# LayerNorm's shift: from VectorE to GpSimd, in both stages of a hybrid block

**Trace summary.** The page is one execution under the profiler, slowest core; times in us unless marked ns, Lnnn a source line. Parts: engine busy times, 40 slices in busy tenths (PEclk is TensorE's granted clock), DMA queues, the critical chain, the costliest instruction groups (busy, mean ns, idle before and its releaser), DMA issues. The chain is left out here.

```text
span 3058.3 us, 38562 instructions
## 1 busy us (share of the span) xinstructions
PE 2721.7 (89%) x13124; PEld 2079.4 (68%) x13124; DVE 2407.7 (79%) x2650; ACT 1544.2 (50%) x2421; POOL 1832.0 (60%) x968
## 2 busy tenths in 40 slices
PE   3699999999998778899999999999999999999978
PEld 3577778778777535676766766766767667667666
DVE  4888888888888158797887887887888878878892
ACT  3121221221221256667577577676676775775761
POOL 0323323323333058787787787787877877877890
PEclk7799999999999789999999999999999999999989
DMA  3000000000000111021020110210210211102100
GB/s 123 7 15 15 27 14 14 27 14 14 27 14 7 42 62 56 8 77 53 25 77 26 52 57 22 77 57 22 77 56 22 77 41 37 56 22 69 56 15 14
DMA packets 58223, 120.13 MB, mean 39 GB/s; under 512 B 8001, under 2 KB 35650, under 8 KB 58050
## 3 DMA queue, kind: packets, MB, share of 16 engines
q1 hardware_dynamic: 54336, 117.88, 11.1%
q10 hardware_dynamic: 3714, 0.05, 0.1%
HBM read 100.62 MB, written 17.30 MB: 39 GB/s over the span
## 5 line engine op out<-in xcount | busy, mean ns | idle before, releaser
L1513 POOL TENSOR_TENSOR drive<-b_all,du 128x1024 f32<-128x1024 f32 x512 | 1237.1, 2431 | 290.6 <-DVE state L1560 287.2
L1560 DVE TENSOR_TENSOR_SCAN state<-pd,drive 128x1024 f32<-128x1024 f32 x512 | 1157.5, 2279 | 243.7 <-ACT pd L1382 106.6
L1382 ACT ACTIVATE pd<-delta,a_neg 128x511 f32<-128x511 f32 x1024 | 659.2, 680 | 248.9 <-DVE state L1560 248.4
L1049 PE MATMUL py<-ident,state 128*128 128x128 f32 x4096 | 531.1, 280 | 116.5 <-DVE state L1560 87.5
L1049 PEld LDWEIGHTS py<-ident,state 128*128 128x128 f32 x4096 | 476.8, 144 | 226.2 <-DVE state L1560 117.4
L735 POOL TENSOR_TENSOR prod<-prod 128x512 f32<-128x512 f32 x128 | 237.1, 1877 | 479.4 <-DVE prod L809 479.4
L1216 PE MATMUL pm<-xh,w_dt 128*128 128x512 f32 x512 | 232.9, 599 | 30.8 <-ACT xh L1415 30.8
L696 ACT COPY quarters_in<-pc 128x512 f32<-128x512 f32 x64 | 37.4, 585 | 410.9 <-PE pc L544 410.9
L1186 PE MATMUL pm<-m_hidden,tap_diag 128*128 128x512 f32 x512 | 227.8, 593 | 0.8 <-ACT xh L1410 0.8
L1216 PEld LDWEIGHTS pm<-xh,w_dt 128*128 128x128 f32 x512 | 95.3, 192 | 134.3 <-issue 131.9
L1334 PE MATMUL pm<-wd,m_hidden 128*128 128x256 f32 x768 | 181.4, 396 | 1.1 <-DVE m_hidden L1604 1.1
(11 more groups left out here) (171 smaller groups left out, 4879.5 us busy)
## 6 DMA issues: line engine op xcount, KB each, us to landing
b_all<-b_mid SPq DMA_DIRECT2D x128, 512.0 KB, 6.1
x_in<-in_L_attn_a_x SPq DMA_DIRECT2D x16, 512.0 KB, 3.9
x_mid<-x_res SPq DMA_DIRECT2D x16, 512.0 KB, 2.8
x_front<-x_mid SPq DMA_DIRECT2D x16, 512.0 KB, 4.5
x_back<-x_mid SPq DMA_DIRECT2D x16, 512.0 KB, 4.2
out_x<-x_back SPq DMA_DIRECT2D x16, 512.0 KB, 3.2
filt<-in_L_attn_a_filter_time SPq DMA_DIRECT2D x1, 1024.0 KB, 12.7
w_in<-in_L_attn_b_W_in SPq DMA_DIRECT2D x1, 1024.0 KB, 14.3
```

Of the source, the lines that this page charges most:

```text
L1049: mm = nc.tensor.matmul(ps_y[:, t * P:(t + 1) * P], state[u % STATES][:, j, t * P:(t + 1) * P], ident[:], start=(g == 0 and j == 0 and t = ...
L1382: e = nc.scalar.activation(decay[u % 2][:, j, 1:], delta[:, k, 1:], ACT.Exp, scale=a_neg[:, k, n:n + 1])
L1513: nc.gpsimd.tensor_tensor(drive[u % DRIVES][:], b_all[:, g * GN:(g + 1) * GN, :], du[:, k, :].unsqueeze(1).to_broadcast([P, GN, L]), ALU.m ...
L1560: nc.vector.tensor_tensor_scan(state[u % STATES][:].rearrange("p g n -> p (g n)"), decay[u % 2][:].rearrange("p g n -> p (g n)"), drive[u ...
```

**Timings so far.**

| | before |
|---|---|
| time, median of 3 runs | 3059.56 us (3059.52 to 3061.78) |
| profiled execution, its own time | 3060.14 us |
| its span | 3058.3 us |
| granted TensorE clock, mean | 0.957 |
| busy: TensorE matmul | 2721.7 us (89%) |
| busy: VectorE | 2407.7 us (79%) |
| busy: GpSimd | 1832.0 us (60%) |
| busy: ScalarE | 1544.2 us (50%) |
| scan, 512 x on VectorE | 1157.5 us, mean 2279 ns |
| drive, 512 x on GpSimd | 1237.1 us, mean 2431 ns |
| idle of GpSimd before the drives, ended by the scan | 287.2 us |

**Computes.**

```python
def _layernorm(x, axis=-1, eps=1e-05):
    m = jnp.mean(x, axis=axis, keepdims=True)
    v = jnp.var(x, axis=axis, keepdims=True)
    return (x - m) / jnp.sqrt(v + eps)
...
    x = x + _L0_attn_a_ref(_layernorm(x, axis=-1), ...)   # long convolution, by DFT
    x = x + _L0_ffn_ref(_layernorm(x, axis=-1), ...)      # gated FFN
    x = x + _L0_attn_b_ref(_layernorm(x, axis=-1), ...)   # selective scan
    x = x + _L0_ffn_ref(_layernorm(x, axis=-1), ...)      # gated FFN
```

**Change tried.** The mean is now stored negated (-0.5 instead of 0.5 as the factor on the sum of the two halves' means). GpSimd, after the power, waits for its own result and multiplies it by minus the mean into the shift. VectorE's shift is gone, and its slot in the tables is no longer read.

```diff
@@ merge_moments, both stages
-            nc.vector.tensor_scalar(moments[:, :, 0:1], merged[:, :, 0:1], 0.5, None, ALU.mult).then_inc(done, 1)
+            nc.vector.tensor_scalar(moments[:, :, 0:1], merged[:, :, 0:1], -0.5, None, ALU.mult).then_inc(done, 1)
...
-        def row_scale(moments):
-
-            return nc.gpsimd.tensor_tensor(moments[:, :, 2:3], moments[:, :, 1:2], neg_half[:].unsqueeze(2), ALU.pow)
+        def scale_and_shift(pool, moments, shift, scaled, shifted, count):
+
+            nc.gpsimd.tensor_tensor(moments[:, :, 2:3], moments[:, :, 1:2], neg_half[:].unsqueeze(2), ALU.pow).then_inc(scaled, 1)
+            pool.wait_ge(scaled, count + 1)
+            nc.gpsimd.tensor_tensor(shift, moments[:, :, 0:1], moments[:, :, 2:3], ALU.mult).then_inc(shifted, 1)
@@ stage 1 (stage 2 the same, without [p])
                 def ln_scale(b, p, w):
                     pool.wait_ge(ln_moments[w], b * 6 + 6)
-                    row_scale(moments[p][:, w]).then_inc(ln_rstd[w], 1)
+                    scale_and_shift(pool, moments[p][:, w], shift[p][:, w], ln_rstd[w], ln_shifted[w], b)
...
-                def ln_shift(b, p, w):
-                    dve.wait_ge(ln_rstd[w], b + 1)
-                    nc.vector.scalar_tensor_tensor(shift[p][:, w], moments[p][:, w, :, 0:1], -1.0, moments[p][:, w, :, 2:3],
-                                                   ALU.mult, ALU.mult).then_inc(ln_shifted[w], 1)
...
-                        if s == DVE1_AT["shift"][w]:
-                            ln_shift(b, p, w)
```

More of the change, by code:

```diff
@@ L1517, in ln_scale @@
                     pool.wait_ge(ln_moments[w], b * 6 + 6)
-                    row_scale(moments[:, w]).then_inc(ln_rstd[w], 1)
+                    scale_and_shift(pool, moments[:, w], shift[:, w], ln_rstd[w], ln_shifted[w], b)
                 def softplus_fix(b, k):
@@ L1568, in ln_moment @@
                     merge_moments(dve, stats[:, w], merged[:, w], moments[:, w], ln_moments[w], b * 6)
[L1570 to L1573, removed]
                 def zero_pads(b):
@@ L1624, in part @@
                         ln_moment(b, x_back[p], 1)
-                    if s == DVE_AT["shift1"]:
-                        ln_shift(b, 1)
                     if s == DVE_AT["moment0"]:
@@ L1629, in part @@
                         ln_moment(b, x_front, 0)
-                    if s == DVE_AT["shift0"]:
-                        ln_shift(b, 0)
                     if s == DVE_AT["pads"]:
```

**Effect.** Faster: a run takes 0.77% less time than it did.

| | before | after |
|---|---|---|
| time, median | 3060.38 us (3059.52 to 3061.78, 4 runs) | 3037.03 us (3033.19 to 3040.52, 4 runs) |
| ratio, 95% interval | | 0.9923 [0.9906, 0.994] |
| span of the profiled execution | 3058.3 us | 3038.2 us (its own time 3039.96 us) |
| granted TensorE clock, mean | 0.957 | 0.960 |
| scan, 512 x on VectorE | 1157.5 us | 1157.1 us |

The kernel is 23.35 us (0.8%) faster.

A forecast was written before the change was run, and what follows sets the result against it. In the second stage the scan (VectorE), drive (GpSimd) and decays (ScalarE) were taken to pace each other, TensorE's sums following the scan. Sum: 3059.6 - 29 + 1 = 3031 us, range 3020 to 3046.

The forecast's parts named there:

- The hold: Second stage: VectorE's shift, inputs in SBUF, waits until GpSimd's running instruction ends; one shown takes 2.23 us.
- The number of held shifts: Second stage: about 13 of its 32 shifts are held, from an excess of 27.2 us over 0.14 us each.
- The saving on a held one: Second stage: the scan can start at about 2187.6, what waits for it some 2.1 us sooner; 27.2 us in all.
- The saving on free shifts: Second stage: a free shift costs VectorE 0.08 us, times 32, removed on top of the 27.2 us.
- The loss in the first stage: First stage, second norm: GpSimd's multiply may start ScalarE 0.1 us later, 16 times, about 1.5 us lost.
- The way to slower: VectorE holds GpSimd's multiply, 0.7 us before TensorE 16 times in first stage; second stage's gain lost; about 3068 us; slower 0.04.

**Why the prediction was right, and where it was off.**

**The cause.** The second stage's first shift in each sequence, 4 columns and 0.14 us when free, stood in VectorE's order where GpSimd was in a pair of drives; it started 0.15 us after the second of them had begun (2187.56 against 2187.41). Both its inputs are in SBUF, and it did not end until that drive ended: 2.23 us, 13 times in the 16 sequences, with the next scan behind it and TensorE behind the scan. The change took it out of that place. With only this one shift put back on VectorE the kernel took 3061.13 us, 0.9999 of before (0.999 to 1.0009). With the shift still on VectorE but issued directly behind the previous scan, before GpSimd's drive began, it took 3034.29 us, 0.9906 of before. With a useless two-input operation of two columns added at the old place it was held for 2.22 us again and the time was 3062.43 us; with a one-input operation there it took 0.15 us and the time was 3034.27 us (one run each). That is shown, not only argued. That both inputs must be in SBUF is borne out by one opcode in the changed kernel's trace: with both in SBUF it took up to 2.21 us on four columns, with one in PSUM at most 0.43 us on 256, also inside a drive. The Trainium skill has the rule on its page "SBUF — State Buffer", section "Who interferes with whom": a VectorE instruction with two SBUF inputs and a GpSimd instruction that reads SBUF contend for a shared pair of ports, which is an exclusive lock: the first keeps it for its whole instruction and the other is blocked. These traces agree: the held operations end within 0.03 us of the running drive's end.

**The hold was read rightly before the run**, from one row of the timeline (a 2.23 us shift that ended with GpSimd's drive) and from the sum over all shifts of the stage (31.71 us where 32 x 0.14 = 4.5 us was due), not from the median of 140 ns. The number of held shifts, 13, was right as well.

**The saving on a held one was put a little too high.** The prediction took about 2.1 us for each; the power that both kernels have moved ahead by 26.26 us in 13 sequences, 2.02 us each. The prediction let the scan start as soon as VectorE was free. But with the 0.15 us operation added there the distance between the scans stays 2.69 us, as without it, so another wait ends last. By the traces it is TensorE's sum that frees the scan's state buffer: it ended at 2175.27 in the changed kernel and at 2174.80 with the one-input operation added, and both times the scan started 0.12 us later (2175.39 and 2174.92), behind the ends of VectorE's last operation (2175.30 and 2174.90). In the kernel before, that sum ended at 2187.60, so without the hold the scan could start at about 2187.72, and not at the 2187.6 of the prediction: by this estimate the hold cost 1.99 us. No run changed the sum to test it.

**The saving on free shifts was wrong.** The prediction added 0.08 us of VectorE for each of 32 shifts, about 2.6 us. The half period around the second norm's shift (w=1), which was never held, has 71.68 us before and 71.67 us after, and with all but the first norm's shift of the second stage moved, the ratio is 0.9999. Here a moment of VectorE that nothing waited for was worth nothing.

**The loss in the first stage was put at 1.5 us**, from ScalarE starting 0.1 us later 16 times. The mechanism was read rightly at the place: from the power, GpSimd's operation ahead of the shift, to ScalarE's start it took 1.34 us before (536.87 to 538.21) and 1.43 us after (537.36 to 538.79). But it does not add up: the kernel after is 0.49 us behind at the seventh of this stage's 32 powers (247.30 us against 246.81 us) and 0.45 us at the last (1002.04 us against 1001.59 us), so the period of this stage is set by another chain. Not even the 0.45 us can be put down to the change: with only the second stage's first shift put back, the first stage is that of the changed kernel, and its last power comes at 1001.58 us. That this term, 1.5 us too many lost, and the 2.6 us too many saved on free shifts cancel for the most part in the forecast is luck. ScalarE's start in the kernel after, where it sat idle for 1.65 us before (the view's window ends after three of the four):

```profile
538.79 1.58 ACT L684 ACTIVATE x_norm<-x_res,shift,moments 128x256 f32<-128x256 f32 x3 [1.72 <-POOL shift L117]
```

**What the sum left out are the two ends of the second stage.** The terms of the prediction, 27.2 us saved on held shifts, 2.6 us on free ones and 1.5 us lost in the first stage, come to 28.3 us. In the profiled executions the account is 26.26 - 1.74 - 4.4 = 20.1 us, and by the medians 23.35 us are won. Up to the first held shift the kernel after falls from 0.45 us to 1.74 us behind, and after the last one it gives back 4.4 us. In the stretch before the first held shift the windows from 1170 to 1195 us, before and then after, differ in the granted clock, 1.00 against 0.86 (columns: window, its length, busy time of PE, PEld, DVE, ACT and POOL with their counts, granted clock, DMA share, GB/s):

```profile
1170.00:1195.00 25.00, 20.27 (x98) 11.83 (x96) 19.90 (x11) 22.10 (x31) 19.53 (x9) 1.00 0.00 1
```

```profile
1170.00:1195.00 25.00, 21.08 (x94) 12.46 (x93) 17.84 (x10) 20.05 (x27) 17.84 (x8) 0.86 0.00 1
```

The traces with the shift put back, with it behind the previous scan and with the one-input operation have 0.86 there too, and all of these take about 107 us between the two powers around it; the kernel before takes 105.1 us, and that with the two-input operation, at 0.93, takes 105.6 us. So this loss goes with the clock and not with the held shift. At the end, busy time and granted clock of the two windows from the last power to the end, before and then after, in the same columns:

```profile
3014.70:3058.30 43.60, 33.28 (x128) 26.14 (x128) 7.30 (x13) 12.09 (x15) 1.01 (x1) 0.87 0.04 12
```

```profile
2992.10:3038.20 46.10, 35.66 (x128) 27.90 (x128) 7.14 (x12) 12.10 (x15) 1.18 (x2) 0.81 0.04 12
```

The same 128 matmuls keep TensorE busy for 35.66 us instead of 33.28 us, as the granted clock is 0.81 instead of 0.87 there; it is a mix of the levels 2.4 and 1.2 GHz, at the end of a kernel whose engines run empty. With the one-input operation added, the same stretch of that execution had 0.88 and took 42.7 us, and its whole span was 3032.5 us. So a part of the 6 us by which the forecast missed goes with the clock at the two ends of the stage (in the steady stretch between them it is 0.99 before and 1.00 after), and the runs of the changed kernel spread with their mean clock, from 3033.19 us at a mean clock of 0.962 to 3040.52 us at 0.959. What decides where it falls was not tested.

**The way to slower did not come.** It needed the multiply on GpSimd to be held by VectorE in front of TensorE. It was held, but only in the first norms of the first stage, in eight of them by about 1 us, where ScalarE applies the norm only later: at 501.90, when the held multiply had ended at 500.76 (its rows are in the last section).

**What to carry to other kernels.**

Look at the spread and the sum of an instruction's durations, not at its median: in these traces a small VectorE operation with both inputs in SBUF lasted until the GpSimd operation that had just begun was over. Moving it a few instructions, to right behind the event that GpSimd also waits for, brought as much as moving it to another engine (3034.29 us against 3037.03 us here). The changed kernel still has such places in the same norm: the first operations that merge its moments (L104 and L105), also on four columns in SBUF, have a mean of 909 and 777 ns in the second stage where free ones take about 0.16 us. Whether moving them would gain anything was not tried.

**What the runs showed of the hardware.**

The hold goes both ways. In the first stage GpSimd's new multiply, 0.20 us when free, took up to 1.22 us. In the timelines of the kernel after, GpSimd and VectorE:

```profile
499.55 1.21 POOL L117 TENSOR_TENSOR shift<-moments 128x4 f32<-128x4 f32 x1
...
499.48 1.22 DVE L814 TENSOR_TENSOR fold<-prod 128x1024 f32<-128x1024 f32 x1
```

VectorE's fold, with both inputs in SBUF, started 0.07 us earlier and ended at 500.70; the multiply ended at 500.76. The scan, whose decays lie in PSUM, was not held beside a drive: all 512 take 2.25 to 2.29 us in the kernel after, whether GpSimd is in a drive or not. A held instruction is booked as busy and not as idle: the page's 79% for VectorE and the idle time before the scan did not show these waits at all, only the row's duration did.
